# Perceiver kernel: order of the key-row copies of head pair 0, and how the swapped transposed mask is made

### What is the reference?

```python
q = (x @ Wq.T + bq).heads(16)          # head width 8
k = (ctx @ Wk.T + bk).heads(16)
v = (ctx @ Wv.T + bv).heads(16)
s = q @ k.T + mask * (-BIG)            # 128 x 2048 per head
x = x + softmax(s) @ v @ Wo.T + bo     # then layer 0's gated scan and experts, and layer 1
```

### Which lines change?

`R` is the large buffer that holds `K6`, `kparts`, `MT`, `MTs` and the byte masks. The copies of head pair 0 are now ordered by part and begun when that part is ready; the later pairs follow in the same order of parts without a wait. `MTs` was made by two GpSimd transfers out of `MT`; now the byte mask is loaded from HBM a second time, with its halves swapped, and GpSimd converts it.

```diff
 sp.dma_start(u8t, A["mask_t"]).then_inc(L["mt"], 16)
+for j in range(2):
+    sp.dma_start(u8ts[64 * j:64 * j + 64], A["mask_t"][64 - 64 * j:128 - 64 * j]).then_inc(L["ms"], 16)
...
-sp.wait_ge(st("k_split"), 8)
 for hp in range(PAIRS0):
-    for i, (kp, _) in enumerate(TERMS):
-        for j in range(2):
-            r = 64 * j + TERM_ROWS[i]
-            h = 16 * hp + HD0 * j
-            sp.dma_start(K6[r:r + HD0, hp, :, :].rearrange("p b k -> p (b k)"),
-                         kparts[h:h + HD0, kp, :]).then_inc(st(k6_sem(hp)), 16)
+    for part, ready in enumerate(("k_hi", "k_mid", "k_split")):
+        if hp == 0:
+            sp.wait_ge(st(ready), 8)
+        for i, (kp, _) in enumerate(TERMS):
+            for j in range(2):
+                r = 64 * j + TERM_ROWS[i]
+                h = 16 * hp + HD0 * j
+                if kp == part:
+                    sp.dma_start(K6[r:r + HD0, hp, :, :].rearrange("p b k -> p (b k)"),
+                                 kparts[h:h + HD0, kp, :]).then_inc(st(k6_sem(hp)), 16)
...
 pool.tensor_scalar(MT.rearrange("p c q -> p (c q)"), u8t, -1.0, BIG, ALU.add, ALU.mult)\
     .then_inc(mark("mt_ready"), 1)
-reached(pool, "mt_ready")
-for j in range(2):
-    pool.dma_start(MTs[64 * j:64 * j + 64].rearrange("p c q -> p (c q)"),
-                   MT[64 - 64 * j:128 - 64 * j].rearrange("p c q -> p (c q)")).then_inc(L["ms"], 16)
+pool.wait_ge(L["ms"], 32)
+pool.tensor_scalar(MTs.rearrange("p c q -> p (c q)"), u8ts, -1.0, BIG, ALU.add, ALU.mult)\
+    .then_inc(mark("mts_ready"), 1)
...
 neg_max(0)
 reached(pe, "c16")
-reached(pe, "mt_ready")
-pe.wait_ge(L["ms"], 32)
+reached(pe, "mts_ready")
 pe.wait_ge(st("cln"), 8)
```

More of the change, by code:

```diff
@@ L125 @@
             "s_proj", "attn_out", "lin2", "gateT_psum", "gbias"],
-    "pool": ["maskq", "mt_ready"],
+    "pool": ["maskq", "mt_ready", "mts_ready"],
     "dve": ["c16", "q_split", "pv_clear", "o_zero", "v_ready", "gate_raw", "at_first", "at_second", "lf_ready", "gms", "go_ready",
@@ L263, in build @@
         u8t = a2.take(CHUNKS * S, U8)
+        u8ts = a2.take(CHUNKS * S, U8)
         m1 = mask1[:, :, :].rearrange("p b k -> p (b k)")
```

### What does the profiler show before the change?

How to read it: one execution, slowest core, us unless ns; L and a number is a source line. 1 busy time by engine, 2 the same in 40 slices (tenths; PEclk the granted TensorE clock), 3 DMA queues, 4 the chain that set the end, 5 groups by cost and what they waited for, 6 DMA issues and landing times. The chain is left out here.

```text
span 577.9 us, 11581 instructions
## 1 busy us (share of the span) xinstructions
PE 514.2 (89%) x4574; PEld 316.0 (55%) x4574; DVE 353.8 (61%) x885; ACT 313.3 (54%) x604; POOL 136.3 (24%) x128
## 2 busy tenths in 40 slices
PE   5969888999899999979799789999996999878897
PEld 2632344444454678666455336576552657535697
DVE  4737787888326468876667875545766554573411
ACT  4744887777737434440565664454883545053542
POOL 3400660000005013281455600003771000010000
PEclk9998999999898999998899999999999999999899
DMA  8464445300000000000000000000000000250000
GB/s 306 102 126 100 100 96 177 124 3 2 2 3 0 1 1 2 0 2 1 0 1 1 0 1 2 1 2 1 0 1 1 1 2 2 101 245 1 1 2 9
DMA packets 4370, 21.97 MB, mean 38 GB/s; under 512 B 1087, under 2 KB 1607, under 8 KB 3287
## 3 DMA queue, kind: packets, MB, share of 16 engines
q1 hardware_dynamic: 4156, 20.72, 12.1%
q0 software_dynamic: 160, 0.52, 0.5%
HBM read 14.29 MB, written 0.13 MB: 25 GB/s over the span
## 5 line engine op out<-in xcount | busy, mean ns | idle before, releaser
L1661 DVE CUSTOM_DVE_ANT_0 mask<-PS,maskq 128x512 bf16<-128x512 f32 x128 | 83.1, 688 | 27.7 <-PE PS L1011 24.0
L705 ACT ACTIVATE mask<-PS 128x512 f32<-128x512 f32 x128 | 74.5, 596 | 20.4 <-PE PS L1051 15.8
L596 POOL TENSOR_TENSOR tiny<-tiny,halves 128x8 f32<-128x8 f32 x34 | 55.6, 1636 | 94.5 <-DVE tiny L1817 94.4
L1940 DVE CUSTOM_DVE_ANT_0 R<-PS,mask 128x512 f32<-128x512 f32 (+1 forms) x60 | 33.8, 608 | 29.0 <-PE PS L1332 28.8
L1332 PE MATMUL PS<-R 64*128 64x512 f32 (+1 forms) x160 | 39.0, 571 | 4.4 <-DVE tiny L1940 4.2
L1067 PE MATMUL PS<-mask,R 128*9 128x128 f32 x1024 | 41.5, 278 | 0.0
L777 ACT ACTIVATE R<-PS 128x512 f32<-128x512 f32 x34 | 20.3, 597 | 36.3 <-PE PS L1249 34.6
L929 PE MATMUL PS<-c 128*128 128x512 bf16 x152 | 37.7, 393 | 1.8 <-ACT R L886 0.9
L1359 PE MATMUL PS<-R 128*64 128x128 f32 x544 | 38.5, 280 | 0.1
L1359 PEld LDWEIGHTS PS<-R 128*64 128x64 f32 x544 | 28.9, 136 | 17.3 <-ACT R L829 7.9
L833 ACT ACTIVATE R<-R,tiny 128x2176 f32<-128x2176 f32 x12 | 25.2, 2102 | 23.6 <-DVE tiny L1947 23.6
(11 more groups left out here) (329 smaller groups left out, 991.7 us busy)
## 6 DMA issues: line engine op xcount, KB each, us to landing
R<-R SPq DMA_DIRECT2D x96, 64.0 KB
R<-in_w_dram SPq DMA_DIRECT2D x1, 4608.0 KB, 13.8
w<-in_w_dram SPq DMA_DIRECT2D x1, 2989.5 KB, 12.3
w_ctx<-in_ctxT_dram SPq DMA_DIRECT2D x4, 512.0 KB, 6.4
rows<-in_rows_dram SPq DMA_DIRECT2D x1, 996.0 KB, 12.3
c<-in_c_dram SPq DMA_DIRECT2D x1, 647.5 KB, 9.2
w<-in_c_dram SPq DMA_DIRECT2D x1, 576.0 KB, 9.5
R<-R POOLq DMA_DIRECT2D x2, 256.0 KB, 9.7
```

Of the source, the lines that this page charges most:

```text
L596: pool.tensor_tensor(rnk1[:, n % 2, :], ssk1[:, n % 2, :], halves[:, 0:8], ALU.pow).then_inc(st("krn"), 1)
L705: act.activation(PT0[:, i % 3, :], PS[:, P2_BANKS[i % 3], :], ACT.Exp).then_inc(st("exp0"), 1)
L1661: v.tensor_tensor_reduce(junk[:, i % 2, :], PS[:, P1_BANKS[i % 3], :], maskq[:, c * 512:(c + 1) * 512], 1.0, LOWEST, ALU.add, ALU.max, mx0 ...
L1940: v.tensor_tensor_reduce(SC[m % 6][:, k * 512:k * 512 + n], PS[:, 2 * (u % 2) + j, 0:n], mask1[:, pair // PAIRS1, k * 512:k * 512 + n], 1. ...
```

### How long did it take before?

| | |
|---|---|
| Median of 3 runs | 577.31 us (577.23 to 580.96) |
| Profiled execution | 579.9 us, its span 577.9 us |
| Mean granted TensorE clock | 0.979 |
| Busy: PE, DVE, ACT, POOL | 89%, 61%, 54%, 24% of the span |
| SyncE copies inside SBUF | 96 of 64 KB |
| GpSimd copies inside SBUF | 2 of 256 KB, median 9.7 us to landing |

### What happened to the run time?

Change in run time: -0.57%.

| | before | after |
|---|---|---|
| Median (each 22 runs) | 579.1 us | 574.07 us |
| Ratio after/before | | 0.9943, 95% interval 0.9921 to 0.9965 |
| Profiled execution, its span | 579.9 us, 577.9 us | 573.42 us, 571.6 us |
| Mean granted TensorE clock | 0.979 | 0.984 |
| First score step, first maxima transposition | 41.47 us, 56.97 us | 37.36 us, 49.92 us |

Faster, by 0.57%: 0.0057 x 579 = 3.3 us. The forecast was 7.0 us (577.31 to 570.3), and a gain of over 1% was given a chance of 0.63; the measured gain is under half of the forecast. 574.07 us lies inside the stated range of 568.3 to 575.3 us. The two medians lie 5.0 us apart, further than the ratio says; the means of the same runs, 578.4 and 575.2 us, lie 3.2 us apart, as it does. The ratio and its interval are used here.

The account below looks back on a forecast made before the run. The prediction took the kernel to be bound by a DMA wait where the change acts. Removing 4.74 us of waiting and 2.75 us of half clock summed to 7.5 us; it predicted 570.3 us, range 568.3 to 575.3.

Parts of the forecast that it names:

- a gain of over 1%: Whole kernel time: faster by over 1% was given chance 0.63, within 1% 0.34, slower 0.03.
- The kernel waits there on DMA, and the clock falls with the idle stretch: First score step: TensorE idles 4.74 us for head pair 0's copies; the clock falls with it to 0.50.
- The early start brings the landing forward by 2.2 us: Key-row copies: they start at 20.90 us, not 23.18 us, about 2.2 us earlier; this alone would give 575.1 us.
- Without the GpSimd transfers head pair 0 lands 2.8 us after its last issue, near 33 us: Copies of head pair 0: twelfth issued near 30.0 us, landing about 2.8 us later, near 33 us, ahead of 36.73.
- GpSimd's transfers held the copies up: Key-row copies: two 256 KB transfers issued from 28.37 us ran alongside; how much they delayed the copies no row showed directly.
- Head pair 1 lands just ahead of the fifth score step (step 4): Step 4: head pair 1 lands near 41.7 us, just ahead of the step at 42.3 us.
- All 4.74 us of waiting and 2.75 us of half clock go: 7.5 us: First score steps: the whole 4.74 us wait goes, and 2.75 us of half clock over three steps; sum 7.5 us.
- What follows shifts as a whole: After the score steps: the remaining chain of steps should shift as a whole; no separate size given.

### Why the time fell, and why by less than half of the forecast

**The main cause of the gain**, as far as the traces tell, is that the two GpSimd transfers of 256 KB are gone. They filled the DMA engines from about 30 to 34 us, just when SyncE's key-row copies of head pairs 0 and 1 were to land. These copies also queue behind another load of SyncE's, six rows of constants of 64 KB each, which by the count of packets in flight hold three DMA engines until 27 to 32 us. In three traces of the kernel before, head pair 0 ended TensorE's wait 9.4 to 10.6 us after these rows had released their engines; in two traces of the changed kernel it took 6.3 us both times. With the mask's part of the change alone, TensorE did not wait at the first score step, waited 0.47 us at the fifth and reached the first maxima transposition (the maxima, for short) at 50.72 us (before: 53.58 to 56.97 us; after: 49.92 and 51.83 us). With the early copies alone it was reached at 53.24 us. These are one trace each. The whole time does not separate the two parts: each alone measured a ratio of 0.995, and both together 0.9943, all within each other's intervals.

Step by step:

- *The kernel waits there on DMA, and the clock falls with the idle stretch.* Right. With the idle time filled by dummy matmuls the granted clock from 41 to 48 us was 1.00, not 0.52, and the way from the first step to the maxima took 12.56 us, not 15.50 us.
- *The early start brings the landing forward by 2.2 us.* Wrong in the traces. The start did move, by 2.27 us, but three of the eight engines that carry the copies are held by the 64 KB rows, and the copies queue there whenever they begin. The early copies alone gave a first step at 39.25 us, where an unchanged kernel whose rows ended at the same time gave 39.58 us.
- *Without the GpSimd transfers head pair 0 lands 2.8 us after its last issue, near 33 us.* Wrong in size: near 37.3 us, over 7 us after it. The lag at the end of the stream was used for its beginning, where the rows' hold is still being worked off.
- *GpSimd's transfers held the copies up.* Right in kind, and in the traces the larger part of the change.
- *Head pair 1 lands just ahead of the fifth score step (step 4).* Nearly: no wait in one trace of the changed kernel, 0.64 us in the other.
- *All 4.74 us of waiting and 2.75 us of half clock go: 7.5 us.* **This is the step that failed.** In the pair of traces that it was read from it is nearly right (7.05 us at the maxima). But both terms came from one execution, the longest of three in that stage. The others had 2.59 us of waiting at step 0, or 0.34 us there and 2.09 us at step 4, and a low clock of 3.4 us instead of 6.8 us. Nor did all waiting go: the changed kernel waited 0.64 us in one trace, and 1.94 us at step 0 and 0.64 us at step 4 in the other. The maxima come at 54.88 us in the mean of three traces before and at 50.88 us in the mean of two after: 4.0 us. Of the 3.5 us that are missing from 7.5 us, 2.1 us are the first trace of before being longer than its mean (56.97 against 54.88 us), and 1.4 us are the changed kernel coming later than the forecast's 56.97 - 7.5 = 49.47 us. The whole time gained 3.3 us, 2.0 to 4.6 by the interval.
- *What follows shifts as a whole.* Roughly. From the maxima to the end of the span it took 520.9, 522.3 and 523.0 us before, 521.7 and 523.8 us after: 0.7 us more in the mean, less than the spread within either kernel. That something is given back is neither shown nor ruled out; the low stretches of the clock fall differently in each execution, the first after the maxima at 120 us in one trace, at 154 us in another. In the eleven traces of the kernels before and after and of the trials between them, the way from the maxima to the end tended to be longer the more such stretches of 3.4 us it held (the one at the very end not counted): 519.0 us with two, 520.0 to 522.3 us with four, 520.9 to 523.8 us with five, 523.9 us with six. That spread of 4.9 us is as large as what the change wins before the maxima.

Not settled: why the 64 KB rows end at 27 us in one execution and at 32 us in another, and why the early copies alone measured a ratio of 0.995 when the trace shows so little for them. The granted clock goes with the time of a run (correlation -0.81 over 35 runs of the kernel before); its mean was 0.982 there and 0.985 in the changed kernel and in the runs with the early copies alone. But it was 0.985 too with the idle time filled, where the ratio was 0.9994, so the clock by itself does not settle it. Splitting the loads of the 64 KB rows by head pair won nothing while GpSimd's transfers remained (ratio 1.0003): head pair 1 came 2.61 us late. It was not tried together with the change.

### What carries over to other kernels?

In this kernel the landing of small transfers was set by the engines that they shared, not by their own issue or size: look for long packets and for few-row transfers in flight ahead of them, and for other queues' transfers in the stretch where they have to land. Two loads of three rows of 64 KB held three DMA engines for some 14 us (17.0 to 31.4 us in the first trace of before), and the copies that were spread over these engines waited for the slowest. And before a wait of a few microseconds is taken as the gain, its size is wanted from more than one execution: this one was 4.7 us in one trace, 2.6 us in another, and split into 0.3 and 2.1 us at another step in a third.

### What did the runs show of the hardware?

- A packet of 64 KB took 6.0 to 7.1 us where three of them ran at once beside other loads (two batches, 17.0 to 31.4 us; 3.0 to 7.4 us over the other traces with such rows), and 2.4 us for the first four where six ran one behind another (3.6 and 2.8 us for the last two).
- A row viewed as 16 pieces of 4 KB that lie side by side was still moved as one packet of 65,536 bytes.
- Dummy matmuls in place of an idle stretch of some 4 us kept the granted clock at 1.00 (2.4 GHz) from 41 to 48 us; with the idle stretch it was 0.50 (1.2 GHz) for 3.4 or 6.8 us, and 6.8 us of it cost 2.9 us (15.50 us, not 12.56 us, from the first score step to the maxima).
